# Attention units in longer groups, with ten buffers of exponentials instead of six

**Profiler page.** One profiled execution on the slowest core, in us unless ns is written; L12 is line 12 of the kernel. 1 busy time (PEld: TensorE's weight loads), 2 busy tenths in 40 slices (PEclk: granted clock), 3 DMA queues, 4 the chain that ended last, 5 costly groups with the idle time before them and its releaser, 6 DMA issues.

```text
span 2683.9 us, 32154 instructions; the slowest of 8 cores (2672.5 to 2683.9 us)
## 1 busy us (share of the span) xinstructions
PE 2598.7 (97%) x10176; PEld 1155.6 (43%) x10176; DVE 1701.8 (63%) x1984; ACT 869.8 (32%) x1031; POOL 44.9 (2%) x85
## 2 busy tenths in 40 slices
PE   6999999999999999999999999999999899999997
PEld 3445444334554433345444333354444344444443
DVE  4654664783485488655755888556456876766663
ACT  2431431451152155412513555214223221311300
POOL 0000000000000000000000000000000001000001
PEclk8999999999999999999999999999999999999999
DMA  5435635424444432266255222453142224334134
GB/s 187 126 105 173 179 94 172 126 87 149 150 133 156 144 116 73 89 180 172 90 176 159 85 79 88 119 170 124 63 157 71 95 63 157 118 99 137 56 110 149
DMA packets 96610, 333.91 MB, mean 124 GB/s; under 512 B 14400, under 2 KB 27328, under 8 KB 83648
## 3 DMA queue, kind: packets, MB, share of 16 engines
q1 hardware_dynamic: 83904, 289.46, 35.5%
q0 software_dynamic: 11536, 41.95, 4.5%
q10 hardware_dynamic: 1008, 0.47, 0.1%
HBM read 273.10 MB, written 37.75 MB: 116 GB/s over the span
## 4 chain that ended last, share of the span: by engine, by line
PE 83%; DVE 6%; DVEq 4%; DMA 2%; issue 2%; ACT 1%; SPq 0%; POOL 0%; ACTq 0%; POOLq 0%
PE ps L565 20%; PE ps L648 17%; PE ps L1042 14%; PE ps L611 12%; PE ps L631 11%; PE ps L1064 3%; PE ps L586 3%; PE ps L639 2%; DMA sF<-s_scr 2%; DVE prod L1186 2%; DVEq L1188 1%; PE ps L598 1%; DVE acc_t L766 1%; DVEq L1207 1%; PE ps L572 1%
## 5 line engine op out<-in xcount | busy, mean ns | idle before, releaser
L565 PE MATMUL ps<-X,wring 128*128 128x512 f32 x1280 | 561.9, 598 | 8.8 <-ACT X L842 8.8
L1042 PE MATMUL ps<-z,gu 128*128 128x512 f16 x2048 | 451.1, 383 | 8.2 <-DVE gt L1175 8.1
L882 ACT ACTIVATE P<-ps,consts 128x1024 f32<-128x1024 f32 (+1 forms) x448 | 399.1, 944 | 175.4 <-PE ps L611 141.6
L648 PE MATMUL ps<-QA,wring 128*128 128x512 f32 x1024 | 445.0, 596 | 0.0
L611 PE MATMUL ps<-QA,K 64*128 64x512 f32 (+3 forms) x1984 | 374.0, 498 | 11.7 <-ACT P L882 11.7
L565 PEld LDWEIGHTS ps<-X,wring 128*128 128x128 f32 x1280 | 244.6, 192 | 318.6 <-issue 318.6
L631 PE MATMUL ps<-P,V 128*64 128x512 f32 (+3 forms) x1984 | 359.6, 488 | 4.6 <-DVE QA L777 2.7
L1042 PEld LDWEIGHTS ps<-z,gu 128*128 128x128 fp8e4 x2048 | 201.8, 99 | 257.8 <-issue 22.9
L766 DVE TENSOR_TENSOR acc_t<-acc_t,P 128x1024 f32<-128x1024 f32 (+2 forms) x320 | 303.3, 948 | 12.6 <-DVE acc_t L766 0.9
L648 PEld LDWEIGHTS ps<-QA,wring 128*128 128x128 f32 x1024 | 194.9, 191 | 250.2 <-issue 250.2
L611 PEld LDWEIGHTS ps<-QA,K 64*128 64x128 f32 x1984 | 168.6, 186 | 227.8 <-issue 217.6
(11 more groups left out here) (128 smaller groups left out, 1775.4 us busy)
## 6 DMA issues: line engine op xcount, KB each, us to landing
wring<-wsl SPq DMA_DIRECT2D x80, 1024.0 KB, 8.3
wf<-wgu SPq DMA_DIRECT2D x128, 512.0 KB, 4.7
wf<-wdn SPq DMA_DIRECT2D x64, 512.0 KB, 4.7
gu<-qgu SPq DMA_DIRECT2D x64, 512.0 KB, 3.8
QA<-rot SPq DMA_DIRECT2D x256, 64.0 KB, 2.0
dnw<-qdn SPq DMA_DIRECT2D x16, 1024.0 KB, 5.9
X<-xL SPq DMA_DIRECT2D x16, 512.0 KB, 11.8
xn_scr<-X POOLq DMA_DIRECT2D x16, 512.0 KB, 4.8
```

The lines of the kernel that those rows point to most:

```text
L565: mm = e.matmul(bank(k, u, b), ws[:, kc * 256 + b * 128:kc * 256 + b * 128 + 128], wx[:, kc * TW:(kc + 1) * TW], start=kc == 0, stop=kc == ...
L648: mm = e.matmul(bank(k, u, b), ws[:, kc * 256 + b * 128:kc * 256 + b * 128 + 128], k.QA[:, kc * TW:(kc + 1) * TW], start=kc == 0, stop=kc ...
L882: e.activation(queries(p_of(k, i), i), queries(slot(k, u), i), AF.Exp, bias=c_[:, 0:1], scale=0.125).then_inc(m["free%d" % (u % 3)], 1)
L1042: mm = e.matmul(bank(k, u, b), k.gu[:, o:o + 128], z[:, kc * TW:(kc + 1) * TW], start=kc == 0, stop=kc == NC - 1)
```

**Old kernel.**

| what | value |
|---|---|
| time, median of 3 runs | 2683.03 us |
| the profiled execution: time | 2685.38 us |
| the profiled execution: span of its slowest core | 2683.9 us (cores 2672.5 to 2683.9) |
| TensorE (PE) busy | 2598.7 us, 97% |
| VectorE (DVE) busy | 1701.8 us, 63% |
| ScalarE (ACT) busy | 869.8 us, 32% |
| scores (L611), TensorE | 374.0 us |
| products with the values (L631), TensorE | 359.6 us |
| chain that ended last, share of TensorE | 83% |

**Task.**

```python
# H = 16 heads, KVH = 4, HD = 64, LAT = 256, WIN = 256
x = hidden
x = x + global_latent_attn(rmsnorm(x, norm1_w), g_wq, g_kv_down, g_k_up, g_v_up, g_wo)   # causal
x = x + local_gqa_attn(rmsnorm(x, norm2_w), l_wq, l_wk, l_wv, l_wo)      # causal, last 256 keys
# sdpa: softmax(q k^T / sqrt(HD), masked) v, with q and k after rope and qk_norm

xn = layernorm(x0)
s = attn(xn)                              # the two layers above
up_ = bitlinear(xn, w_up); gate = silu(bitlinear(xn, w_gate))
g = silu(bitlinear(gate * up_, w_down))   # weights to three levels, activations to 8 bits
out = x0 + s * g
```

**Modification.** A row's units are cut in groups by a list of cuts: the first group has six units, the following ones six in the full layer from the second tile on and four elsewhere, with no regard to the ends of head pairs. In each group the scores of all its units come first (with a sum of an older unit between them), then the products of the units up to four before the cut, then the denominators of the pairs that end there; before, a denominator came one group later. Four further buffers of exponentials lie in X[(t + 1) % 2], which makes ten (`rings`); the load of the next tile's x therefore moves from after the projections of the local row to after its last unit that used these buffers.

```diff
@@ -177,9 +177,19 @@
 RING = 6
 
 
-def order_of(layer, t):
-
-    return 2, 2
+def rings(tab):
+
+
+
+    had = {}
+    for row_ in tab:
+        for j, x in enumerate(row_):
+            x.buf = (j if x.n % 2 == 0 or j < len(row_) - 4 else j - 8) % (RING + 4)
+            x.had = had.get(x.buf)
+            had[x.buf] = x
+
+
+rings(UNITS)
 
 
 CHAINS = (("Q0", "K", "Q1", "Q2", "Q3"), ("K", "Q0", "Q1", "Q2", "Q3"))
@@ -231,36 +241,45 @@
                     limit[0] = 192
             else:
                 yield what, n, 0, next(use)
+        if n == 2 * NT - 1:
+            yield "lxf", 0, 0, None
+
+
+        u = UNITS[n]
+        cuts = list(range(6, len(u) - 1, 6 if layer == 0 and t else 4)) + [len(u)]
+        scored, summed, made = 0, 0, 0
+        for c, cut in enumerate(cuts):
+            last = cut - 4
+            for a in range(scored, cut):
+                yield "S", n, u[a], next(use)
+                if a == 3:
+                    yield "ss", n, 3, None
+                if a > 3 and summed < last:
+                    yield "ac", n, u[summed], None
+                    summed += 1
+            scored = cut
+            if c == 0:
+                yield "ss", n, 4, None
+            while summed < last:
+                yield "ac", n, u[summed], None
+                summed += 1
+            final = c == len(cuts) - 1
+            for x in u[made:len(u) - 2 if final else cut - 4]:
+                yield "PV", n, x, None
+
+            for x in u[made:len(u) - 2 if final else cut - 4]:
+                if x.ends:
+                    yield "den", n, x, next(use)
+            made = len(u) - 2 if final else cut - 4
+            if c and not final:
+                yield from weigh(c * among // (len(cuts) - 2) - (c - 1) * among // (len(cuts) - 2))
         if layer and t + 1 < NT:
             yield "load", t + 1, 0, None
-        if n == 2 * NT - 1:
-            yield "lxf", 0, 0, None
-        u = UNITS[n]
-        size, lag = order_of(layer, t)
-        groups = [u[a:a + size] for a in range(0, len(u), size)]
-        for i in range(len(groups) + lag):
-            sums = list(groups[i - 1]) if 0 < i <= len(groups) else []
-            for x in groups[i] if i < len(groups) else []:
-                yield "S", n, x, next(use)
-                if sums:
-                    yield "ac", n, sums.pop(0), None
-            for x in sums:
-                yield "ac", n, x, None
-            if i == 2:
-                yield "ss", n, 4, None
-            for x in groups[i - lag] if i >= lag else []:
-                yield "PV", n, x, None
-            if i == 1:
-                yield "ss", n, 3, None
-
-            for x in groups[i - lag - 1] if i > lag else []:
-                if x.ends:
-                    yield "den", n, x, next(use)
-            if 2 < i < len(groups):
-                yield from weigh((i - 2) * among // (len(groups) - 3) - (i - 3) * among // (len(groups) - 3))
-        for x in groups[-1]:
-            if x.ends:
-                yield "den", n, x, next(use)
+        for x in u[summed:]:
+            yield "ac", n, x, None
+        for x in u[made:]:
+            yield "PV", n, x, None
+        yield "den", n, u[-1], next(use)
         for j in range(4):
             yield "wo", n, j, next(use)
             yield from weigh(out)
@@ -447,7 +466,9 @@
 
 def p_of(k, x):
 
-    return k.P[:, (x.i % RING) * 1024:(x.i % RING) * 1024 + 1024]
+    if x.buf >= RING:
+        return k.X[(x.n // 2 + 1) % 2][:, (x.buf - RING) * 1024:(x.buf - RING) * 1024 + 1024]
+    return k.P[:, x.buf * 1024:x.buf * 1024 + 1024]
 
 
 def x_pair(k, buf, j):
@@ -488,7 +509,10 @@
     what, n, i, u = ev
     if what == "load":
         if n:
-            wait_full(e, k, USE[("proj", 2 * n - 1, 4)])
+
+            x = [x for x in UNITS[2 * n - 1] if x.buf >= RING][-1]
+            e.wait_ge(m["pv"], x.i + 1)
+            e.wait_ge(m["acc"], x.nacc)
         for j in range(4):
             e.dma_start(out=x_pair(k, n % 2, j), in_=k.xL[n, :, j * 1024:(j + 1) * 1024]
                         ).then_inc(m["xl%d" % j], 16)
@@ -874,9 +898,9 @@
         e.activation(k.rn[:, :], k.lq[:, :], AF.Exp, bias=0.0, scale=-0.5).then_inc(m["rn"], 1)
     if what == "S":
         wait_full(e, k, u)
-        if i.i >= RING:
-            e.wait_ge(m["pv"], i.i - RING + 1)
-            e.wait_ge(m["acc"], UNIT_ROW[i.i - RING].nacc)
+        if i.had is not None:
+            e.wait_ge(m["pv"], i.had.i + 1)
+            e.wait_ge(m["acc"], i.had.nacc)
         if n and layer == 0 and i.opens and i.p == 0:
             e.wait_ge(m["sst"], 64 * t)
         e.activation(queries(p_of(k, i), i), queries(slot(k, u), i), AF.Exp,
@@ -987,7 +1011,7 @@
     if what == "lgu":
         s = 16 * n + i
         if s == 0:
-            wait_full(e, k, USE[("proj", 2 * NT - 1, 4)])
+            wait_full(e, k, USE[("wo", 2 * NT - 1, 0)])
             e.wait_ge(m["wst0"], 16 * 32)
             e.wait_ge(m["wst1"], 16 * 32)
         if s >= 4:
```

More of the change, by code:

```diff
@@ L233, in events @@
                 yield what, n, 0, next(use)
-        if layer and t + 1 < NT:
-            yield "load", t + 1, 0, None
         if n == 2 * NT - 1:
@@ L264, in events @@
+            if c and not final:
+                yield from weigh(c * among // (len(cuts) - 2) - (c - 1) * among // (len(cuts) - 2))
+        if layer and t + 1 < NT:
+            yield "load", t + 1, 0, None
+        for x in u[summed:]:
[3 more added lines that the diff above has]
+        yield "den", n, u[-1], next(use)
         for j in range(4):
```

**Outcome.** Change in run time: +3.0%.

The kernel became slower: 2777.01 us (median of 6 runs) against 2699.39 us for the kernel before (6 runs, its first three among them), a ratio of 1.0299 with a 95% interval of 1.022 to 1.0379. The prediction was 2639 us, range 2618 to 2662. Its span was 2673.9 us before and 2751.0 us after, 77.1 us more.

The account below looks back on a forecast made before the run. The prediction took TensorE to set the pace in the attention, busy 40.00 of 40 us. From 2683 us it took 46 for switches, added 5 for new waits and took 3 for score waits: 2639 us, range 2618 to 2662.

Parts of the forecast that it names:

- A switch costs 0.34 us per cycle of scores and products: Attention on TensorE: a cycle of two full units takes 3.78 us, weight loads explain 3.44, two switches the remaining 0.34.
- 135 cycles x 0.34 = 46 us: Attention, all rows: cycles of scores and products fall from 224 to 89, saving 46 us on TensorE's path.
- 5 us for new waits: Attention: VectorE, busy 36.96 of 40 us, and three PSUM buffers shared with ScalarE take back 5 us of the gain.
- counter-case: Attention and X load: VectorE over 90% busy eats the gain, delays denominators; late X adds some 5 us in three tiles; about 2698 us.
- 3 us of score waits removed: Attention: the longer lag removes score waits on exponentials, a gain of 3 us.
- The later load of X stays hidden: Next tile's load: 11.8 us from issue to landing, hidden behind two output blocks of 13.9 us each.

**Why the prediction was wrong.**

**Main cause.** The change puts each denominator right behind the products of its pair, one group earlier than before, and the row's last four sums behind the denominator of the last pair but one. VectorE takes its list in the order of the program. It stands idle until a denominator's reciprocal arrives from ScalarE (5.30 us once in the last full tile, 2.90 us at the end of a local row, 142.7 us in all against 63.0 us before), and the sums and masks queued behind it come late for the next denominator, where TensorE stands up to 4.41 us. TensorE's waits at the denominators rose from 11.0 to 56.3 us on core 3, whose whole time rose by 77.1 us. With the row's last sums put first the core took 25.3 us less; with the denominators of the full layer, from the second tile on, also put behind the next group's scores, 30.6 us less again. So the order alone, with long groups, ten buffers and the late load kept, is worth 55.9 of the 77.1 us. A part of that is clock: after such a wait denominators take 1.98 us instead of 1.08, and the output blocks lost 8.2 us, which came down to 1.9 us over the kernel before with the last sums first (446.1 against 444.2 us). An estimate of all that the clock can have cost, from core 3's mean granted clock over its span, 0.991 before and 0.983 after, is 2751.0 x 0.017 - 2673.9 x 0.009 = 23 us at most; waits lie in it too.

**Second cause.** A run of scores outruns ScalarE. Between scores and exponentials there are three PSUM buffers. A full unit's scores need 0.86 us of TensorE by its weight loads before the change, and the exponentials of a run follow each other by 1.00 us. Six full units' scores took 5.81 us in the last full tile; with half of the exponentials' columns left out the same six took 5.35. Before, groups of two had products to do while ScalarE caught up. With the order mended, halving the exponentials took 29.0 us more off (2695.1 to 2666.1 us). In the full rows from the second tile on, groups of three units instead of six, so with 44 switching cycles more, took 514.4 us instead of 525.8. The run with half exponentials takes work away from ScalarE altogether, so it bounds what the pacing costs and doesn't price it exactly. The Trainium skill, "TensorEngine Tiling (Array Packing)", section "PSUM Bottleneck", says that tiling speeds up TensorE but not the emptying of PSUM. In these traces the emptying is the slower side, 1.00 us against 0.86 us per unit; no run here leaves the tiling out.

Step by step:

- **A switch costs 0.34 us per cycle of scores and products.** Right for full units. Two full units took 3.78 us per cycle before, so six took 3 x 3.78 = 11.34 us; in one group of six, with the exponentials halved, they took 10.65 us, and the 0.69 us won is 2 x 0.34 to the rounding. With full exponentials, as the change has them, it was 11.11 us: 0.23 us won for two cycles removed, so two thirds of the saving went to the pace of the exponentials. The Trainium skill, "TensorEngine Tiling (Array Packing)", section "Key Properties", says that a change of the tiling mode drains TensorE; the traces show a cost per cycle, which holds two changes, and nothing of what happens inside.
- **135 cycles x 0.34 = 46 us.** This was too much as a sum over all rows, for the reason just given and because 40 of the 135 cycles lie in the five rows whose pairs have four units. A local row's steady cycle of four units with its denominator took 6.75 us before, 6.97 us after, and 6.64 us with half exponentials: at best 0.11 us won. Why so little remains there was not settled.
- **5 us for new waits.** This is the step that failed most. It went by busy shares (VectorE at 36.96 of 40 us as the next limit) and by three PSUM buffers shared with ScalarE, and gave no price for either. The denominators' waits rose by 45.3 us and the scores' by 12.1 us, with VectorE's work all but unchanged (1701.8 and 1704.5 us). Neither the place of the denominators nor that of the last sums was priced, though the diff moves both. The forecast's own counter-case named held-up denominators, but only through a VectorE that is full; it was not full, it stood idle at one denominator and was late at the next.
- **3 us of score waits removed.** Wrong in sign: 11.7 us became 23.8 us.
- **The later load of X stays hidden.** Right: the projections wait 10.1 us for their input, 10.4 us before.

A rival cause, that VectorE simply has too much work in the attention, fell: reordering the same work took away 55.9 us. With the order mended and the exponentials halved the core came to 2666.1 us, 7.8 us below the kernel before, so most of the 46 us stays missing even then, above all in the five rows whose pairs have four units; why is open. Three things were not tried: the same move of the denominators in those five rows, where 9.6 of the 16.9 us of waits left by both edits of order lie, a fourth PSUM buffer for scores, and the clock's share by itself.

**What to carry to other kernels.**

When a change regroups work on the bottleneck engine, follow the list of every in-order engine beside it: an operation moved earlier that waits for a round trip (here TensorE, ScalarE, back to VectorE) holds up all that is queued behind it, and busy shares don't show this. Longer groups need buffers on every hop: here the exponentials had ten, but a run of scores was still held to ScalarE's pace through three. Before counting a saving per switch over all groups, take the steady cycle of each shape from the trace, and compare a group with one of the same shapes.

**What the runs showed of the hardware.**

A wait of 4 us on TensorE costs more than itself: in the 4 us in which a wait of 4.23 us at the end of a local row ended, in the kernel after, the granted clock was 0.65 on average, with TensorE busy for 3.57 us, and in the next 4 us it was 0.92. At full clock these 8 us would have held at most 4 x 0.35 + 4 x 0.08 = 1.7 us more work. The transfers that run at the end of the row don't do this by themselves. With the row's last sums put first the wait there was 0.64 us, the same traffic followed (DMA share 1.04), and the granted clock stayed at 1.00 (core 3; us, busy PE, PEld, DVE, ACT, POOL; clock, DMA share, GB/s):

```profile
1358.00:1360.00 2.00, 2.00 (x6) 0.91 (x5) 0.69 (x1) 2.00 (x3) 0.00 (x0) 1.00 1.04 420
```
